# Query stage: denominators, quotients and mixing by tiles, the routing in three pieces by lots of eight

### Which function is being tuned?

```python
xn = layernorm(x)
x = x + gnn(xn, src, dst) + mix(xn)
x = x + ffn(layernorm(x))
# mix, for 8 heads of 64; KV and K_ones are sums over all tokens
Q_phi = max(exp(-0.5 * l2(q)**2), 1e-8) * exp(min(q @ omega_q, 50))
QKV = einsum('bhsm,bhmd->bhsd', Q_phi, KV)
QK_ones = einsum('bhsm,bhm->bhs', Q_phi, K_ones)
out = (QKV / QK_ones[..., None]) @ Wo
# ffn: top-2 experts of each token, a slot in the expert's list by order of token
logits = flat @ router_w
sel_logits, expert_idx = top_k(logits, 2)
weights = softmax(sel_logits)
slot = position of the token in the list of its expert
keep = slot < cap
expert_inputs[se, slot] = flat[st]
```

### What was edited?

The denominators are computed for one tile at a time with the tokens on partitions (128x8): the features are the stationary operand and the mask of key sums moves. They are inverted, widened by ScalarE to 128x512 and transposed four times into the bank that the quotient reads. The quotient and its split go by tiles. The 0/1 matrix and its setup are gone. The mixing runs 6 steps behind the projection instead of 10. The lots are 1, then five of 8, then two of 4 tiles, with a ring of 16 rows of x1 for 12. The routing of a lot is cut in three: `lift` and the first choice, the second choice and the counts one step later, and the record with the slots another step later; on TensorE the prefix stands ahead of the mixing, and on VectorE the placing ahead of the row work. The diff is cut to its core.

```diff
-        RR = 12
+        RR = 16
+        SIZES = (1,) + (8,) * 5 + (4,) * 2
+        LOT = max(SIZES)
+        NL = len(SIZES)
+        BEGIN = [sum(SIZES[:n]) for n in range(NL)]
+        OWNER = [n for n in range(NL) for _ in range(SIZES[n])]
+        SIDES = 4
+        assert len(OWNER) == NT and all((b - 1) % RR + t <= RR for b, t in zip(BEGIN, SIZES))
...
-        rec = fixed(ctx, nc, "qr_rec", [H, W])
-        recs = fixed(ctx, nc, "qr_recs", [H, 2, W], F32R)
+        rec = fixed(ctx, nc, "qr_rec", [P, 2, H])
+        recw = fixed(ctx, nc, "qr_recw", [P, 2, D])
         k1c = fixed(ctx, nc, "qr_k1c", [P, KC, H])
-        pick = fixed(ctx, nc, "qr_pick", [H, KC, P])
-        picks = fixed(ctx, nc, "qr_picks", [H, KC, P], F32R)
-        phin = fixed(ctx, nc, "qr_phin", [P, 2, W])
-        phins = fixed(ctx, nc, "qr_phins", [P, 2, 2, KC, W], F32R)
+        phin = fixed(ctx, nc, "qr_phin", [P, 2, KC, P])
+        phins = fixed(ctx, nc, "qr_phins", [P, 2, 2, KC, P], F32R)
...
-        NORM, QUOT, SPLIT, MIX, TURN, SCORE, ROUTE, PLACE = 1, 6, 7, 10, 11, 12, 16, 17
+        TOTAL, QUOT, MIX, TURN, SCORE, LIFT, COUNT, PLACE = 4, 5, 6, 7, 8, 9, 10, 11
...
+        def place_of(r):
+
+            return (r - 1) % RR
+
+        def through(n):
+
+            return sum(SIZES[a] for a in range(n % SIDES, n + 1, SIDES))
...
         def lot(s, lag):
-            b, c = divmod(s - lag, KC)
-            return b if c == 0 and 0 <= b < NQ else None
-        STEPS = max(NI, KC * (NQ - 1) + PLACE + 1)
+            r = s - lag
+            return OWNER[r] if 0 <= r < NT and (r == NT - 1 or OWNER[r + 1] > OWNER[r]) else None
+        STEPS = max(NI, NT + PLACE)
...
+            for n in range(NL):
+                pool.wait_ge(sent_to, n + 1)
+                for t in range(SIZES[n]):
                     for kk in range(2):
-                        pool.indirect_dma_start(out=dram["xe"], out_offset=bass.IndirectOffsetOnAxis(ap=at[:, b % 3, kk, t:t + 1], axis=0),
-                                                in_=x1[:, (4 * b + t) % RR, :], in_offset=None, bounds_check=EX * CAP - 1,
-                                                oob_is_err=False).then_inc(sent[b % 3], 16)
-            for a in range(3):
-                pool.wait_ge(sent[a], 32 * sum(tiles(b) for b in range(a, NQ, 3)))
+                        pool.indirect_dma_start(out=dram["xe"], out_offset=bass.IndirectOffsetOnAxis(ap=at[:, n % 2, kk, t:t + 1], axis=0),
+                                                in_=x1[:, place_of(BEGIN[n] + t), :], in_offset=None, bounds_check=EX * CAP - 1,
+                                                oob_is_err=False).then_inc(sent[n % SIDES], 16)
...
-            def split_rec(b):
-                act.wait_ge(inverted, b + 1)
-                act.wait_ge(carried, KC * b)
-                nc.scalar.activation(recs[:, 0, 0:wide(KC * b)], rec[:, 0:wide(KC * b)], ACT.Copy).then_inc(r_high, 1)
-
-            def split_phi(i):
-                b = i // KC
-                act.wait_ge(divided, i + 1)
-                if b >= 2:
-                    act.wait_ge(mixed, 4 * b - 4)
-                nc.scalar.activation(phins[:, b % 2, 0, i % KC, 0:wide(i)], phin[:, i % 2, 0:wide(i)], ACT.Copy).then_inc(n_high, 1)
+            def widen(r):
+                act.wait_ge(inverted, r + 1)
+                if r >= 2:
+                    act.wait_ge(carried, r - 1)
+                nc.scalar.activation(recw[:, r % 2, :].rearrange("p (h f) -> p h f", f=HF), bc(rec[:, r % 2, :].unsqueeze(2), [P, H, HF]),
+                                     ACT.Copy).then_inc(widened, 1)
+
+            def split_phi(r):
+                act.wait_ge(divided, r + 1)
+                if r >= 2:
+                    act.wait_ge(mixed, r - 1)
+                nc.scalar.activation(phins[:, r % 2, 0, :, :], phin[:, r % 2, :, :], ACT.Copy).then_inc(n_high, 1)
...
+                if tile(s, QUOT) is not None:
+                    widen(s - QUOT)
                 if chunk(s, -1) is not None:
                     keep_q(s + 1)
-                if lot(s, 5) is not None:
-                    split_rec(lot(s, 5))
-                if chunk(s, SPLIT) is not None:
-                    split_phi(s - SPLIT)
                 if chunk(s, 0) is not None:
                     feature_map(s)
-                if lot(s, ROUTE) is not None:
-                    b = lot(s, ROUTE)
-                    act.wait_ge(routed, b + 1)
-                    nc.scalar.activation(mom[:, b % 2, 0:tiles(b), 1], mom[:, b % 2, 0:tiles(b), 1], ACT.Sqrt).then_inc(rooted, 1)
-                    act.wait_ge(gapped, b + 1)
-                    nc.scalar.activation(gap[:, 0, 0:tiles(b)], gap[:, 1, 0:tiles(b)], ACT.Exp).then_inc(weighed, 1)
+                if tile(s, QUOT) is not None:
+                    split_phi(s - QUOT)
                 if tile(s, TURN) is not None:
                     take(s - TURN)
+                if lot(s, LIFT) is not None:
+                    n = lot(s, LIFT)
+                    T = SIZES[n]
+                    act.wait_ge(routed, n + 1)
+                    nc.scalar.activation(mom[:, n % 2, 0:T, 1], mom[:, n % 2, 0:T, 1], ACT.Sqrt).then_inc(rooted, 1)
+                if lot(s, COUNT) is not None:
+                    n = lot(s, COUNT)
+                    T = SIZES[n]
+                    act.wait_ge(gapped, n + 1)
+                    nc.scalar.activation(gap[:, 0, 0:T], gap[:, 1, 0:T], ACT.Exp).then_inc(weighed, 1)
                 if s % KC == 1 and s // KC + 1 < NQ:
                     split_x(s // KC + 1)
...
-            def divide(i):
-                w = wide(i)
-                dve.wait_ge(carried, i + 1)
-                nc.vector.tensor_tensor(phin[:, i % 2, 0:w], phi[:, i // KC % 2, i % KC, 0:w], pb[:, 0:w], ALU.mult).then_inc(divided, 1)
-
-            def split_phi(i):
-                w = wide(i)
-                dve.wait_ge(n_high, i + 1)
-                nc.vector.tensor_tensor(phins[:, i // KC % 2, 1, i % KC, 0:w], phin[:, i % 2, 0:w],
-                                        phins[:, i // KC % 2, 0, i % KC, 0:w].bitcast(F32), ALU.subtract).then_inc(n_low, 1)
-
-            def split_rec(b):
-                w = wide(KC * b)
-                dve.wait_ge(r_high, b + 1)
-                nc.vector.tensor_tensor(recs[:, 1, 0:w], rec[:, 0:w], recs[:, 0, 0:w].bitcast(F32), ALU.subtract).then_inc(r_low, 1)
-
-            def invert(b):
-                dve.wait_ge(summed, b + 1)
-                nc.vector.reciprocal(rec[:, 0:wide(KC * b)], pd[0:H, 0:wide(KC * b)]).then_inc(inverted, 1)
+            def invert(r):
+                dve.wait_ge(summed, r + 1)
+                if r >= 2:
+                    dve.wait_ge(widened, r - 1)
+                nc.vector.reciprocal(rec[:, r % 2, :], pd[:, 0:H]).then_inc(inverted, 1)
+
+            def divide(r):
+                dve.wait_ge(carried, r + 1)
+                if r >= 2:
+                    dve.wait_ge(n_low, r - 1)
+                b, t = divmod(r, 4)
+                nc.vector.tensor_tensor(phin[:, r % 2, :, :], phi[:, b % 2, :, t * P:(t + 1) * P],
+                                        pb[:, :].rearrange("p (k t) -> p k t", k=KC), ALU.mult).then_inc(divided, 1)
+
+            def split_phi(r):
+                dve.wait_ge(n_high, r + 1)
+                nc.vector.tensor_tensor(phins[:, r % 2, 1, :, :], phin[:, r % 2, :, :],
+                                        phins[:, r % 2, 0, :, :].bitcast(F32), ALU.subtract).then_inc(n_low, 1)
...
+                if r >= RR:
+                    old = OWNER[r - RR]
+                    dve.wait_ge(stored[old % SIDES], 16 * through(old))
+                    dve.wait_ge(sent[old % SIDES], 32 * through(old))
...
+            def lift(n):
+                T = SIZES[n]
+                full = [P, T, EX]
+                mean, dev = mom[:, n % 2, 0:T, 0], mom[:, n % 2, 0:T, 1]
+                dve.wait_ge(aggregated, BEGIN[n] + T)
+                nc.vector.tensor_tensor(lg[:, 1, 0:T, :], bc(mean.unsqueeze(2), full), bc(wsum[:, :].unsqueeze(1), full), ALU.mult).then_inc(meant, 1)
                 nc.vector.tensor_scalar(dev, dev, LN_EPS, None, ALU.add).then_inc(routed, 1)
+                dve.wait_ge(meant, n + 1)
+                dve.wait_ge(scored, BEGIN[n] + T)
                 nc.vector.tensor_tensor(lg[:, 0, 0:T, :], pl[:, 0:T * EX].rearrange("p (t e) -> p t e", e=EX), lg[:, 1, 0:T, :],
                                         ALU.subtract).then_inc(lifted, 1)
+
+            def choose(n, kk):
+                T = SIZES[n]
+                full = [P, T, EX]
+                if kk == 0:
+                    dev = mom[:, n % 2, 0:T, 1]
+                    dve.wait_ge(rooted, n + 1)
+                    link(nc.vector.reciprocal(dev, dev))
+                    dve.wait_ge(lifted, n + 1)
+                    link(nc.vector.tensor_tensor(lg[:, 0, 0:T, :], lg[:, 0, 0:T, :], bc(dev.unsqueeze(2), full), ALU.mult))
```

(145 more changed lines are left out.)

85 lines of the change are left out of this document (23 added, 62 removed).

### What did one profiled run look like?

One profiled execution on the slowest core, in us unless ns is written; L12 is line 12 of the kernel. 1 busy time (PEld: TensorE's weight loads), 2 busy tenths in 40 slices (PEclk: granted clock), 3 DMA queues, 4 the chain that ended last, 5 costly groups with the idle time before them and its releaser, 6 DMA issues. The chain is left out here.

```text
span 3106.8 us, 36922 instructions
## 1 busy us (share of the span) xinstructions
PE 2529.6 (81%) x11728; PEld 1892.8 (61%) x11728; DVE 1775.2 (57%) x3296; ACT 961.9 (31%) x1828; POOL 1197.3 (39%) x1148
## 2 busy tenths in 40 slices
PE   1888388888888888864999997999999965888887
PEld 1667255565555556543898984556656654666665
DVE  5655177777777777762222224666666673444444
ACT  1333011111111111112333323332333224666665
POOL 1333577777777777720000000012121222444444
PEclk9999699999999999986999998988889877999999
DMA  6677588888888888836345202233333335777776
GB/s 228 204 248 259 160 251 259 263 261 262 261 262 262 262 256 259 260 106 192 95 145 146 78 1 79 69 116 125 122 116 120 117 141 146 154 169 155 153 151 98
DMA packets 262625, 544.53 MB, mean 175 GB/s; under 512 B 47088, under 2 KB 79472, under 8 KB 262453
## 3 DMA queue, kind: packets, MB, share of 16 engines
q0 software_dynamic: 103312, 316.04, 38.2%
q1 hardware_dynamic: 159140, 226.40, 22.1%
HBM read 351.22 MB, written 191.25 MB: 175 GB/s over the span
## 5 line engine op out<-in xcount | busy, mean ns | idle before, releaser
L733 POOL DMA_INDIRECT ea_rows<-vtab,ea_ix x784 | 758.3, 967 | 238.8 <-issue 233.7
L917 PE MATMUL ea_pn<-ea_rows,ea_hot 128*97 128x264 f32 x1568 | 506.3, 406 | 148.6 <-DVE ea_rows L807 141.6
L918 PE MATMUL ea_px<-ea_rows,ea_hot 128*97 128x264 f32 x1568 | 496.3, 399 | 0.0
L807 DVE TENSOR_TENSOR ea_rows<-ea_rows,ea_pb 128x2048 f32<-128x2048 f32 x196 | 445.6, 2273 | 1.7
L917 PEld LDWEIGHTS ea_pn<-ea_rows,ea_hot 128*97 128x97 f32 x1568 | 255.2, 170 | 259.9 <-DVE ea_rows L807 174.2
L1511 POOL DMA_INDIRECT xe<-qr_x,qr_at x98 | 110.5, 1127 | 577.2 <-DVE qr_at L1723 509.0
L1943 POOL DMA_INDIRECT out_dram<-ex_y,ex_to x128 | 210.8, 1647 | 309.9 <-DVE ex_y L2044 281.0
L918 PEld LDWEIGHTS ea_px<-ea_rows,ea_hot 128*97 128x97 f32 x1568 | 267.6, 171 | 100.0 <-issue 12.6
L861 ACT ACTIVATE ea_sums<-ea_pn 97x264 f32<-97x264 f32 x196 | 76.5, 390 | 598.5 <-PE ea_px L918 598.5
L491 PE MATMUL pn_pV<-c_wval,pn_xT 128*128 128x264 f32 x784 | 198.6, 410 | 37.3 <-ACT pn_xT L342 37.3
L2077 PE MATMUL ex_ph<-ex_xTs,ex_w1s 128*128 128x512 f32 x768 | 198.7, 410 | 15.7 <-DVE ex_y L2044 14.2
(11 more groups left out here) (323 smaller groups left out, 3978.1 us busy)
## 6 DMA issues: line engine op xcount, KB each, us to landing
acc<-ea_sums SPq DMA_DIRECT2D x196, 198.0 KB
xe<-ks_blank POOLq DMA_DIRECT2D x8, 4144.0 KB, 18.7
ex_x<-xe SPq DMA_DIRECT2D x32, 1036.0 KB, 5.2
acc<-pn_blank SPq DMA_DIRECT2D x7, 1848.0 KB
qr_ac<-acc SPq DMA_DIRECT2D x49, 264.0 KB
vtab<-pn_v SPq DMA_DIRECT2D x49, 260.0 KB, 3.2
pn_x<-in_x SPq DMA_DIRECT2D x49, 256.0 KB, 6.2
xnT<-pn_xT SPq DMA_DIRECT2D x49, 256.0 KB, 3.6
```

The source lines that it names most:

```text
L733: pool.indirect_dma_start(out=rows[:, q, t, 0:VW], out_offset=None, in_=dram["vtab"], in_offset=bass.IndirectOffsetOnAxis(ap=ix[:, q, t:t ...
L807: nc.vector.tensor_tensor(part, part, bc(weight.unsqueeze(3), [P, GT, H, HF]), ALU.mult).then_inc(scaled, 1)
L917: nc.tensor.matmul(pn[g % 2][0:WR + 1, 0:VH], hot[:, g % 2, s, :], rows[:, q, t, 0:VH], start=(s == 0), stop=(s == GT - 1))
L918: last = nc.tensor.matmul(px[g % 2][0:WR + 1, 0:VH], hot[:, g % 2, s, :], rows[:, q, t, VH:AW], start=(s == 0), stop=(s == GT - 1))
```

### What were the times without the change?

| | us |
|---|---|
| median of three runs | 3096.16 (3093.56 to 3103.33) |
| profiled execution | 3108.47 |
| its span | 3106.8 |
| TensorE matmuls busy | 2529.6 (81%) |
| VectorE busy | 1775.2 (57%) |
| ScalarE busy | 961.9 (31%) |
| GpSimd busy | 1197.3 (39%) |
| query stage, first projecting matmul to last scatter issued | 1893.1 to 2567.1 |

### What did the forecast say?

TensorE was taken as the limit of the query stage, where alone the change acts. Gains of 35 + 22 + 40 less costs of 8 and 10 gave 79 us, with the clock 86 us: 3010 us, range 2978 to 3060 us.

### Faster or slower?

The kernel now needs 3.3% less time.

| | before | after |
|---|---|---|
| median | 3097.94 us (3093.56 to 3103.33) | 2995.32 us (2994.64 to 2999.76) |
| ratio, 95% interval | | 0.9666 [0.9649, 0.9683] |
| profiled execution | 3108.47 us | 2999.76 us |
| its span | 3106.8 us | 2998.1 us |
| query stage, first projecting matmul to last scatter issued | 674.0 us | 566.8 us |

The medians are of four runs each. Ratios use fast executions only; one of the four executions with the placing late took 5025 us in the slow state, and it counts in the median of 3024.46 us given there and not in the ratio.

What follows compares the result with a forecast made beforehand.

Steps and rivals of the forecast that it cites:

- 7 us were added for the clock: Query stage: a clock that stays up between the lots raises the summed gain from 79 to 86 us.
- The wait of the scoring for VectorE: Steps closing a lot: scoring matmuls wait 49.3 us for the placing on VectorE; 35 us of it gained.
- Slow projections: Twelve projecting matmuls behind that wait take 5.05 instead of 3.03 us; 11 such blocks at 2.0 us give 22 us.
- TensorE's own work: Query stage: carrying and denominator matmuls become transposes and small matmuls; together about zero.
- The end of the stage: Last stretches, with a shorter pipeline: 40 us gained, less 8 us for eight scatters instead of two in the last lot.
- New waits: Step with the split of x: reciprocal and widening held up 0.5 to 2 us before the carry, costing some 10 us.
- The rival by way of the clock: Every step: clock falls behind totals, turning and scoring, 2 us or more each, plus VectorE waits; 3115 us, slower 0.07.
- The reciprocal of 3.3 us on VectorE: Query stage: VectorE loses a reciprocal of 3.3 us per lot, named as a gain with no separate term in the sum.

Runs made afterwards that it cites:

- the placing late: The changed kernel with the prefix again behind mixing, totals and turning on TensorE and the placing again behind the row work on VectorE; 3024.46 us, ratio 0.9744.

### Why was the prediction right, and which of its terms were off?

The main cause, in one place: TensorE limits the query stage, and the change gives it back time in two ways, which are of about equal size when each is made alone. Routing in three pieces with the placing ahead of the row work, put alone into the kernel before with lots of four, took it from 3101.04 to 3039.53 us: the wait ahead of the scoring matmuls went from 52.0 us (over the whole stage) to 0.8 us, and the projecting matmuls from 474 to 404 ns; the part of the stage up to the last projection fell from 579.8 to 511.3 us and the part behind it did not shrink. Denominators, quotients and mixing by tiles alone gave 3046.38 us: the plain step is 9.83 us instead of 10.57 us, and the part of the stage behind the last projection is 64.6 us instead of 94.2 us (up to the last projection 552.1 us instead of 579.8). In the steady stretch of the changed kernel waits and slow matmuls are the larger part: eight steps take 85.2 us instead of 105.8 us, and only 5.9 of these 20.6 us are the shorter plain step. Both together with lots of four give 3011.15 us, and with lots of eight 2995.32 us.

- **The whole.** 3010 us was forecast with a range of 2978 to 3060 us, and 2995.32 us was measured, ratio 0.9666. The side and most of the mechanism held. That the forecast came within 15 us is in part luck: one term that was put at nothing gave some 36 us, and the other terms erred both ways and partly cancelled. 7 us were added for the clock without a row to show them; what no term named is that the scoring matmuls, which ran partly at the lower clock, went from 58.1 to 48.6 us.
- **The wait of the scoring for VectorE: gone, and worth more than was taken.** 35 of 49.3 us were taken as gained; 0.7 us are left. The 49.3 us were read as the wait for the placing, but only 30.1 us of them are; 17.5 us have no named releaser and fall a step earlier, where VectorE does the routing. The new order was given as the reason together with fewer lots. With the prefix behind the mixing and the placing behind the row work again, in the changed kernel, the time rose by about 24 us, a wait of 1.78 us came back in the step, and the projection behind it took 4.58 us instead of 3.0. Yet the wait was then 10.4 us in all, against 45.0 us with tiles alone: the order removes the last 10 us or so, and the cut in three pieces together with the larger lots removes the rest.
- **Slow projections: mis-sized.** One slow projection per lot was counted, 11 times 2.0 us, 22 us. There were two in nearly every lot, one behind the placing (5.05 us) and one behind the routing a step earlier (4.58 us), and in every second lot both took 5.47 us. The 576 matmuls went from 181.1 to 147.4 us busy, 33.7 us.
- **TensorE's own work: the step that failed.** The prediction said that exchanging the carrying and denominator matmuls for transposes and small matmuls comes to about zero, from summed durations of the groups. In the timeline the starts move closer: 10.57 us per step before, 9.83 us after; times 49 tiles this makes an estimate of 36 us. Two things were wrong. The small matmuls were priced at 56.2 us by the scoring matmuls, part of which ran at the lower clock; they took 46.7 us, so the two exchanged groups go from 89.0 to 78.4 us even by their durations. And durations are not what a group adds to the stream. The Trainium skill, page "TensorE: Matmul & The Clock Gate", section "Part 2: What happens when you issue a matmul", says that the drain of one matmul overlaps the fill of the next, so that a duration taken alone is longer than what the matmul adds to a stream. The trace agrees: a row of 1.02 us is followed by the next start after 0.86 us.
- **The end of the stage: too high.** 40 us less 8 us for more scatters in the last lot were taken. The part behind the last projection fell from 94.2 to 72.4 us, 22 us net, and some of that is mixing of four tiles moved ahead of it. 9.7 us of the new wait for the reciprocals stand in this part.
- **New waits: the right place, mis-sized.** 10 us were taken for the step with the split of x, as 0.5 to 2 us of delay each time. The wait ahead of the carrying transposes is 29.9 us, 20.2 us of it up to the last projection. There it is about 1.1 us in the steps that only split x, and about 2.8 us where VectorE also does the first piece of a routing, with the mixing behind these longer ones mostly at 4.59 us instead of 3.00. Cutting VectorE's split of x to 8 columns in the changed kernel, which leaves this part of the computation out, left 13.1 us of that wait (3.4 us up to the last projection) and gave 2967.57 us, about 32 us less; in the profiled executions the query stage is 25.4 us shorter. The split is 2.29 us on VectorE in the trace; the Trainium skill, page "VectorE: DVE Perf Modes", section on the TRN2 errata, has 2291 ns as measured for an fp32 tensor-tensor add of 2048 elements, and the trace agrees.
- **The rival by way of the clock: did not happen.** Totals, turning and scoring stand together as about 2.1 us of small matmuls in every step, and a fall of the clock behind them would have cost 2 us or more in each. In the steady stretch the projections behind them take 2.97 to 3.02 us. The granted clock of the part up to the last projection rose from 0.90 to 0.98. The rows show the lower level (a granted clock of 0.50 over most of the slowest of these blocks, 2105.98 to 2110.00 us) behind a wait ahead of or between small matmuls: 1.65, 1.78, 2.84 and 2.90 us of wait were each followed by twelve slow matmuls (4.58, 4.58, 4.59 and 5.05 us). It is not so behind every such wait: with the routing alone, three of eight waits of 1.83 to 1.87 us were followed by a mixing of 3.05 us, and in the changed kernel one wait of 2.66 us (1982.58 us) was followed by one of 3.01 us.
- **The reciprocal of 3.3 us on VectorE: small.** It was named as a gain without a price. Taken of 8 instead of 512 columns in the kernel before, it gave 3097.77 us, ratio 0.9974, 8 us; some 3.1 us were saved on VectorE in each of 12 blocks, but the idle time ahead of its next operation, the split of the reciprocals, grew from 18.4 to 46.3 us.

What stays open: alone the two halves give 59 and 64 us, together with lots of four 94 us. Part of the missing 29 us (some 16 us either way) is seen. With tiles alone the wait ahead of the carrying transposes is 9.6 us, with the routing in pieces added 37.0 us; it looks as if VectorE's lateness met the wait for scoring first and meets the transposes once that is gone, but no run shows this by itself. The rest was not taken apart. Nor was the cut in three pieces run without the larger lots in the old order, so their shares of the wait they remove are not known. How much of the gain with tiles alone is the shorter step and how much the shorter pipeline was not run separately either.

### What carries over to other kernels?

Where an engine is full, price an exchange of its instructions by the distance between starts in a step without waits, not by the summed durations of groups. Count a wait of TensorE together with the twelve matmuls behind it: here most waits of 1.5 to 2.9 us cost 1.3 to 2.5 us more in the next block of matmuls, and a few cost nothing more. When one wait is taken away, look in the same step for what VectorE still does ahead of the next thing that TensorE needs; here a split of 2.29 us, for the next block of tokens, stood ahead of a reciprocal of 0.2 us, and leaving it out was worth about 32 us. What moving it behind the reciprocal would give was not run.

### What did the runs show of the hardware that was not expected?

- In the kernel before, a wait of 1.65 us between groups of small matmuls was followed by twelve matmuls at 4.58 us instead of 3.0 us, and one of 1.66 us a lot later by twelve at 5.47 us; with tiles alone one of 1.48 us was followed by 4.34 us; yet a wait of 1.09 us ahead of the carrying transposes, in another step of the changed kernel, was followed by mixing at 3.01 us. The length of the wait does not settle it: waits of 1.86 us (routing alone) and 2.66 us (changed kernel) were followed by mixing at 3.05 and 3.01 us.
- The reciprocal of 8x512 elements on VectorE takes 3336 ns, while a tensor-tensor operation of 128x512 takes about 690 ns; the reciprocal of 128x8 takes 201 ns. So the layout with tokens on partitions does the same reciprocals of a block of four tiles in 0.8 us.
- Four eight-column matmuls with a stationary operand of 128x128 (eight records in the trace) cost 0.81 us from the start of the group to the start of the next, and a group of four 128x128 transposes 0.35 to 0.47 us.
